# Softmax row sums from a column of ones in the value product, and output accumulators split by tiles over two PSUM banks

## The edit

The latents' high part gets a 65th column of ones, so that the value product yields each row's sum beside its 64 outputs, and the exponential no longer accumulates. The accumulators of both heads now share two banks by row tile: tiles 7, 6, 0, 5, 1 in bank 6 and tiles 4, 2, 3 in bank 7. So reciprocal and normalisation are done in two halves per head. The entries at which the sums are turned and transferred, and at which the weights are folded, are moved, folding uses two banks in place of one, and the folding weights are loaded during the first head of the pair that folds them.

```diff
-HEAD_START, HEAD_END = (0, NE // 2), (NE // 2 - 2, NE - 2)
+ORDER = [i for tiles in TILES for i in tiles]
+HALVES = ((0, 5), (5, 8))
+HALF_START, HALF_END = ((0, 3), (6, 9)), ((2, 4), (8, 10))
+KO = KL + 1
...
-INVERT_AT, NORM_AT = (9, 2), (10, 3)
-SUMS_AT = {"pe": (6, 9), "act": (6, 8), "dve": (7, 9)}
-FOLD_AT = {"pe": (1, 3), "act": (1, 3), "dve": (2, 4)}
+INVERT_AT, NORM_AT = ((7, 9), (1, 3)), ((8, 10), (2, 4))
+SUMS_AT = {"pe": (5, 7), "act": (5, 7), "dve": (6, 7)}
+FOLD_AT = {"pe": (9, 11), "act": (9, 11), "dve": (9, 11)}
...
-SUMS_BANK, FOLD_BANK = 7, 6
+HALF_BANK, SUMS_BANK, FOLD_BANKS = (6, 7), 7, (6, 7)
...
+    def half_of(h):
+
+        lo, hi = HALVES[h]
+        return ps[:, HALF_BANK[h], 0:(hi - lo) * KO].rearrange("p (i c) -> p i c", i=hi - lo)
...
-                    if fold and a == 1:
+                    if fold and a == 0:
                         if n == 0:
-                            sp.wait_ge(late_lo, p * 2 + 2)
-                        load_part(p + (EARLY + 1), n)
+                            sp.wait_ge(late_lo, p * 2)
+                        load_part(p + EARLY, n)
...
+            pool.memset(lat_h[:, at, KL:KO], 1.0)
...
-                                     ACT.Exp, bias=nmax[:, k:k + 1], accum_out=rsum[:, a, i:i + 1])
+                                     ACT.Exp, bias=nmax[:, k:k + 1])
...
+        def invert(b, p, a, h):
+
+            lo, hi = HALVES[h]
+            dve.wait_ge(weighed, s_no(b, p, HALF_END[a][h]) + 1)
+            dve.reciprocal(rinv[:, a, lo:hi], half_of(h)[:, :, KL]).then_inc(rinv_ready, 1)
+
+        def normalise(b, p, a, h):
+
+            lo, hi = HALVES[h]
+            dve.wait_ge(rinv_ready, half_no(b, p, a, h) + 1)
             dve.scalar_tensor_tensor(
-                out=on[:, :, a * KL:(a + 1) * KL], in0=ps[:, 6 + a, :].rearrange("p (i c) -> p i c", i=NT), scalar=OSCALE / PSCALE,
-                in1=rinv[:, a, :].rearrange("p (i o) -> p i o", o=1).broadcast_to([P, NT, KL]),
+                out=on[:, lo:hi, a * KL:(a + 1) * KL], in0=half_of(h)[:, :, 0:KL], scalar=OSCALE,
+                in1=rinv[:, a, lo:hi].rearrange("p (i o) -> p i o", o=1).broadcast_to([P, hi - lo, KL]),
                 op0=ALU.mult, op1=ALU.mult).then_inc(o_ready, 1)
...
-            if e == HEAD_START[a] and not (first and b == 0):
-                pe.wait_ge(o_ready, p * 2 + (a + b * NH - 1))
-            if e == HEAD_START[0] and fold:
+            for h in range(2):
+                if e == HALF_START[a][h] and (a or not (first and b == 0)):
+                    pe.wait_ge(o_ready, half_no(b, p, a, h) - 1)
+            if e == HALF_START[0][1] and not first:
+                pe.wait_ge(sums_lo, p * 2 + b * 2 * PAIRS)
+            if e == HALF_START[1][0] and fold:
+                pe.wait_ge(late_lo, p * 2 + 1)
+            if e == HALF_START[1][1] and fold:
                 pe.wait_ge(late_lo, p * 2 + 2)
-            if e == HEAD_START[1] and not first:
-                pe.wait_ge(sums_lo, p * 2 + b * 2 * PAIRS)
...
-                out = ps[:, 6 + a, i * KL:(i + 1) * KL]
+                at = ORDER.index(i)
+                h = int(at >= HALVES[1][0])
+                out = half_of(h)[:, at - HALVES[h][0], :]
                 hi, lo = turned[j][:, k, :], turned[j][:, n + k, :]
                 pe.matmul(out, hi, lat_h[:, blk, :], start=(blk == 0), stop=False)
-                pe.matmul(out, hi, lat_l[:, blk, :], start=False, stop=False)
+                pe.matmul(out[:, 0:KL], hi, lat_l[:, blk, :], start=False, stop=False)
                 ins = pe.matmul(out, lo, lat_h[:, blk, :], start=False, stop=(blk == i))
...
                 if fold and e == FOLD_AT["pe"][0]:
                     pe.wait_ge(late_loaded, p * 80 + 80)
-                    if first:
-                        pe.wait_ge(q_copied, b * NH + 2)
-                    else:
-                        pe.wait_ge(o_ready, p * 2 + (b * NH - 1))
-                    fold_queries(late, FOLD_BANK).then_inc(late_folded, 1)
+                    pe.wait_ge(o_ready, half_no(b, p, 0, 0) + 1)
+                    fold_queries(late, FOLD_BANKS[0]).then_inc(late_folded, 1)
                 if fold and e == FOLD_AT["pe"][1]:
-                    pe.wait_ge(late_lo, p * 2 + 1)
-                    fold_values(late, FOLD_BANK).then_inc(late_folded, 1)
+                    pe.wait_ge(o_ready, half_no(b, p, 0, 1) + 1)
+                    fold_values(late, FOLD_BANKS[1]).then_inc(late_folded, 1)
```

More of the change, by code:

```diff
@@ L139, in build @@
     akT_h, akT_l = (akT[:, n * 3 * SEQ:(n + 1) * 3 * SEQ].rearrange("p (a s) -> p a s", a=3) for n in range(2))
-    lat = sb("lat", [P, 2 * NT * KL], F16)
-    lat_h, lat_l = (lat[:, n * NT * KL:(n + 1) * NT * KL].rearrange("p (j c) -> p j c", j=NT) for n in range(2))
+    lat = sb("lat", [P, NT * (KO + KL)], F16)
+    lat_h, lat_l = (x.rearrange("p (j c) -> p j c", j=NT) for x in (lat[:, 0:NT * KO], lat[:, NT * KO:]))
     eps_ln, eps_rms, eps_wo, eps_z = (sb(n, [P, 1]) for n in ("eps_ln", "eps_rms", "eps_wo", "eps_z"))
@@ L150, in build @@
     nmax = sb("nmax", [P, 2 * NT])
-    rsum = sb("rsum", [P, 2, NT])
     rinv = sb("rinv", [P, 2, NT])
@@ L233, in build @@
     pgT_h, pgT_l, pz = carve(akT.bitcast(F32), PG * GC * P // 2, PG * GC * P // 2, PG * HID)
-    pxT_l = lat.bitcast(F32)
+    pxT_l = lat[:, 0:2 * PG * HID // 2].bitcast(F32)
     pxn, pg, pz = (tiles(x, PG) for x in (pxn, pg, pz))
@@ L300, in head_no, with half_no @@
         return p * 2 + (b * NH + a)
+    def half_no(b, p, a, h):
+        return p * 4 + (b * 4 * PAIRS + 2 * a + h)
+    def half_of(h):
+        lo, hi = HALVES[h]
+        return ps[:, HALF_BANK[h], 0:(hi - lo) * KO].rearrange("p (i c) -> p i c", i=hi - lo)
     def ring_of(e):
@@ L407, in pairs @@
         def pairs(b):
-            some_pairs(b, 0, 1, b == 0)
+            some_pairs(b, 0, 1, False)
             if b:
@@ L428, in pairs @@
             sp.wait_ge(weights_stored, 5 * 16)
-            some_pairs(b, 8, LATE - 1, True)
-            some_pairs(b, LATE - 1, PAIRS, False)
+            some_pairs(b, 8, LATE, True)
+            some_pairs(b, LATE, PAIRS, False)
         for b in range(BATCH):
@@ L523, in split_latents @@
             pool.wait_ge(a_rows, t * GROUP + GROUP)
-            pool.tensor_tensor(lat_h[:, at, :], kk[:, :, 0:KL], one.rearrange("p (j c) -> p j c", j=1)
+            pool.memset(lat_h[:, at, KL:KO], 1.0)
+            pool.tensor_tensor(lat_h[:, at, 0:KL], kk[:, :, 0:KL], one.rearrange("p (j c) -> p j c", j=1)
                                .broadcast_to([P, GROUP, KL]), ALU.mult).then_inc(lat_high, 1)
             pool.wait_ge(lat_high, t + 1)
-            pool.tensor_tensor(lat_l[:, at, :], kk[:, :, 0:KL], lat_h[:, at, :], ALU.subtract).then_inc(lat_made, 1)
+            pool.tensor_tensor(lat_l[:, at, :], kk[:, :, 0:KL], lat_h[:, at, 0:KL], ALU.subtract).then_inc(lat_made, 1)
             pool.wait_ge(lat_made, t + 1)
@@ L740, in pair @@
                     act.wait_ge(late_folded, p * 2 + 1)
-                    fold_queries(p + EARLY, late, FOLD_BANK).then_inc(late_hi, 1)
+                    fold_queries(p + EARLY, late, FOLD_BANKS[0]).then_inc(late_hi, 1)
                 if fold and e == FOLD_AT["act"][1]:
                     act.wait_ge(late_folded, p * 2 + 2)
-                    fold_values(p + EARLY, FOLD_BANK).then_inc(late_hi, 1)
+                    fold_values(p + EARLY, FOLD_BANKS[1]).then_inc(late_hi, 1)
                 if e in SUMS_AT["act"] and not first:
@@ L1014, in pair @@
                     low_part(b, p, e - 1)
[L1015 to L1022, removed]
+                for h in range(2):
+                    if e == INVERT_AT[1][h] and not first:
+                        invert(b, p - 1, 1, h)
+                    if e == NORM_AT[1][h] and not first:
+                        normalise(b, p - 1, 1, h)
+                    if e == INVERT_AT[0][h]:
+                        invert(b, p, 0, h)
+                    if e == NORM_AT[0][h]:
+                        normalise(b, p, 0, h)
                 if e in SUMS_AT["dve"] and not first:
@@ L1026, in pair @@
                     dve.wait_ge(late_hi, p * 2 + 1)
-                    fold_queries(p + EARLY, late, FOLD_BANK).then_inc(late_lo, 1)
+                    fold_queries(p + EARLY, late, FOLD_BANKS[0]).then_inc(late_lo, 1)
                 if fold and e == FOLD_AT["dve"][1]:
                     dve.wait_ge(late_hi, p * 2 + 2)
-                    fold_values(p + EARLY, FOLD_BANK).then_inc(late_lo, 1)
+                    fold_values(p + EARLY, FOLD_BANKS[1]).then_inc(late_lo, 1)
         def layernorm(chain, var_ready, rstd_ready, n, rows, eps):
@@ L1145, in _ @@
             each_pair(dve, b, lambda *of: pair(b, *of))
-            invert(b, PAIRS - 1, 1)
-            normalise(b, PAIRS - 1, 1)
+            for h in range(2):
+                invert(b, PAIRS - 1, 1, h)
+                normalise(b, PAIRS - 1, 1, h)
             last_sums(b)
@@ L1243, in issue @@
                 return
```

(21 more changed lines are left out.)

## What the kernel has to compute

```python
q = rms_norm(x @ wq_a.T, q_norm_w) @ wq_b.T              # 32 heads, 128 + 64 (rotary)
kv = x @ wkv_a.T                                         # 64 latents + 64 rotary
scores = (einsum('bshd,bthd->bhst', q_nope, k_nope)
          + einsum('bshd,btd->bhst', q_pe, k_pe)) * scale
scores = where(causal, scores, finfo.min)
probs = softmax(scores, axis=-1)
out = einsum('bhst,bthd->bshd', probs, v).reshape(b, s, NH * V_DIM)
return out @ wo.T
```

## Where the time went without the edit

| | |
|---|---|
| median of 3 runs | 1552.01 us (1551.18 to 1559.9) |
| profiled execution | 1564.35 us, span 1562.6 us |
| busy share of the span | PE 82%, DVE 71%, ACT 63%, POOL 50% |
| 300 to 600 us (batch 0) | PE 237.85, DVE 238.19, ACT 227.05, POOL 179.41 us busy, granted TensorE clock 0.91 |
| 1080 to 1380 us (mostly batch 1's attention) | PE 247.34, DVE 245.08, ACT 250.24, POOL 198.70 us busy, granted clock 0.95 |
| L711 ACT exponential | x512, mean 715 ns (up to 1088 ns for 1024 columns) |
| L718 ACT copy of the high part | x320, mean 938 ns |
| L945 DVE maximum | x512, mean 749 ns |
| L1001 DVE low part | x320, mean 1115 ns |
| L970 DVE reciprocal, 128x8; L976 DVE normalisation, 128x512 | 193 ns; 680 ns |
| L511, L512, L514, L516, L518 POOL, the rotation of one query | mean 2355, 2358, 2345, 1896, 2127 ns |
| L1301, L1302, L1303 PE value product, 64 columns each | x2304 each, 240.9 us busy each |

### Its profile

How to read it: one execution, slowest core, us unless ns; L and a number is a source line. 1 busy time by engine, 2 the same in 40 slices (tenths; PEclk the granted TensorE clock), 3 DMA queues, 4 the chain that set the end, 5 groups by cost and what they waited for, 6 DMA issues and landing times.

```text
span 1562.6 us, 35876 instructions
## 1 busy us (share of the span) xinstructions
PE 1283.7 (82%) x12848; PEld 772.3 (49%) x12848; DVE 1114.2 (71%) x1856; ACT 983.6 (63%) x1931; POOL 774.9 (50%) x408
## 2 busy tenths in 40 slices
PE   6677777888777778789997788888888888889996
PEld 4344444455444445445545355555545554554553
DVE  6677777777788778535558678778887888735555
ACT  5677777677777778411125688888888888731111
POOL 3367777766566666201001467667776767600000
PEclk9799998888899999899998899999999999999998
DMA  5587878787777779730011487878777877961000
GB/s 177 138 146 152 184 152 175 142 181 148 148 155 155 155 150 151 123 146 1 14 68 35 79 158 143 154 138 159 151 153 137 160 144 146 154 160 47 14 13 27
DMA packets 635622, 196.65 MB, mean 126 GB/s; under 512 B 613040, under 2 KB 622384, under 8 KB 634800
## 3 DMA queue, kind: packets, MB, share of 16 engines
q1 hardware_dynamic: 635568, 195.95, 60.7%
HBM read 37.36 MB, written 7.50 MB: 29 GB/s over the span
## 4 chain that ended last, share of the span: by engine, by line
issue 30%; PE 29%; DVE 16%; ACT 11%; SPq 8%; POOL 3%; DMA 3%; DVEq 0%; ACTq 0%; POOLq 0%
DVE nmax L945 6%; PE ps L1270 6%; ACT ps L711 5%; ACT work L718 4%; PE ps L1255 4%; SPq L375 4%; PE ps L1259 4%; PE ps L1258 4%; SPq L372 3%; DVE work L1001 3%; DMA big<-in_wqp 2%; PE ps L1301 2%; PE ps L1167 2%; PE ps L1303 2%; PE ps L1302 2%
## 5 line engine op out<-in xcount | busy, mean ns | idle before, releaser
L945 DVE TENSOR_REDUCE nmax<-ps 128x1 f32<-128x1024 f32 (+7 forms) x512 | 367.5, 749 | 173.4 <-PE ps L1259 172.8
L711 ACT ACTIVATE ps<-ps,nmax 128x1024 f32<-128x1024 f32 (+7 forms) x512 | 365.5, 715 | 165.0 <-DVE nmax L945 164.6
L1001 DVE SCALAR_TENSOR_TENSOR work<-ps,work 128x1024 f16<-128x1024 f32 (+1 forms) x320 | 356.8, 1115 | 49.4 <-ACT work L718 42.8
L511 POOL TENSOR_TENSOR work<-work,sin_d 64x1024 f32<-64x1024 f32 x62 | 146.0, 2355 | 356.9 <-DVE work L965 315.3
L718 ACT ACTIVATE work<-ps 128x1024 f16<-128x1024 f32 (+1 forms) x320 | 300.1, 938 | 36.2 <-ACT ps L711 0.4
L1255 PE MATMUL ps<-akT,work 128*128 128x512 f16 (+3 forms) x768 | 258.9, 337 | 46.7 <-DVE work L1001 37.1
L1258 PE MATMUL ps<-akT,work 128*128 128x512 f16 (+3 forms) x768 | 258.2, 336 | 0.0
L1259 PE MATMUL ps<-akT,work 128*128 128x512 f16 (+3 forms) x768 | 258.0, 336 | 0.0
L1301 PE MATMUL ps<-lat,work 128*128 128x64 f16 x2304 | 240.9, 195 | 15.4 <-DMA work<-work 4.9
L1302 PE MATMUL ps<-lat,work 128*128 128x64 f16 x2304 | 240.9, 195 | 0.0
L1303 PE MATMUL ps<-lat,work 128*128 128x64 f16 x2304 | 240.9, 195 | 0.0
(11 more groups left out here) (161 smaller groups left out, 2155.0 us busy)
## 6 DMA issues: line engine op xcount, KB each, us to landing
work<-work SPq DMA_TRANSPOSE x640, 3.2
big<-in_wot SPq DMA_DIRECT2D x14, 512.0 KB, 4.4
big<-in_x SPq DMA_DIRECT2D x4, 1024.0 KB, 6.5
work<-in_x SPq DMA_DIRECT2D x8, 512.0 KB, 5.2
work<-split_weights SPq DMA_DIRECT2D x2, 2048.0 KB, 13.7
out<-work SPq DMA_DIRECT2D x8, 512.0 KB, 2.8
big<-in_wqn SPq DMA_DIRECT2D x14, 256.0 KB, 2.8
work<-split_weights SPq DMA_DIRECT2D x2, 1184.0 KB, 8.3
```

The lines of the kernel that those rows point to most:

```text
L711: ins = act.activation(scores_of(e)[:, lo:hi], scores_of(e)[:, lo:hi], ACT.Exp, bias=nmax[:, k:k + 1], accum_out=rsum[:, a, i:i + 1])
L945: ins = dve.tensor_reduce(nmax[:, k:k + 1], scores_of(e)[:, lo:hi], AX_X, ALU.max, negate=True)
L1001: dve.scalar_tensor_tensor(out=parts[j][:, cols:2 * cols], in0=scores_of(e)[:, 0:cols], scalar=PSCALE, in1=parts[j][:, 0:cols], op0=ALU.mu ...
```

## On the chip

New time over old: 1.0413, so slower.

The changed kernel took 1620.36 us (median of 4 runs, 1615.85 to 1621.53) against 1555.03 us before (the median of the three runs above, 1552.01 us, with a fourth of 1558.06 us): ratio 1.0413, 95% interval 1.0372 to 1.0454. It is 65 us slower, outside the forecast range of 1526 to 1586 us.

A forecast was written before the change was run, and what follows sets the result against it. With no engine full, GpSimd's query loop was taken to hold a pair to at least 29.6 of 30.5 us; plus 18 us without folding and minus 11 us with it gave plus 7, 1559 us; forecast 1558 us, 1526 to 1586.

The forecast's parts named there:

- GpSimd's loop: Attention: two query rotations on GpSimd make at least 29.6 us of a 30.5 us pair; vanished reads return under 15 us.
- VectorE stalls 1.6 us for ScalarE: Second transfer of head sums, same entry: ScalarE needs 2.9 us after the maximum, VectorE has 1.3 us of work.
- The vanished reads repay about half of it: Pairs without folding: reads removed from ScalarE offset half of VectorE's stall, leaving plus 1 us in 18 pairs, plus 18 us.
- The missing term of TensorE's wait: Value products into bank 7: the forecast held no term for TensorE waiting on the second transfer of the sums.
- a column of ones at nearly nothing on TensorE: Value products: one added column in 65 was claimed to cost nearly nothing on TensorE.
- The missing term of the clock: TensorE: the forecast held no term for its granted clock falling.
- The moved folding of the weights: First batch's 14 folding pairs: earlier load and two banks, less VectorE's waits of about 2 us per entry; minus 11 us.
- The strongest way to the other side: Folds hide entirely in the new slots, giving back 3 us in each of 14 pairs; sums' stall absorbed; 1510 us.

## Review

### Why the prediction was wrong

The forecast was 1558 us, unchanged within 1%; measured were 1620.36 us, 65 us (4.1%) slower than before.

**The main cause.** VectorE's second transfer of the head sums was moved into the same entry as ScalarE's, and TensorE's first product into the bank that this transfer reads was moved to the entry behind it. In each of the 30 pairs with a transfer VectorE stands still for ScalarE (1.83 us on average) and TensorE for VectorE (2.8 to 2.95 us in 28 of them, 2.4 us in two), with the next scores queued behind the wait. With bank 7 needed one entry later (split of 7 tiles and 1) and the transfer one entry later on VectorE, the number of instructions kept, the kernel took 1540.1 us. That is 80 us less, and 0.8% faster than the kernel before.

**Neither wait could be judged alone.** With the split alone the kernel took 1621.3 us, with the later transfer alone 1645.9 us. The three engines form a ring over three slots. A stand of VectorE delays the low parts and so TensorE's next scores (TensorE waits 1.79 us for a low part with the split alone); a stand of TensorE delays the scores and so VectorE's maxima (1.22 us in the changed kernel, 2.41 us with the later transfer alone). Taking one stand away left the other as long or longer: 1.96 us of VectorE's in place of 1.86 with the split alone, 3.79 us of TensorE's in place of 2.91 with the later transfer alone. That both act through the same ring is argued from these waits; the four times do not show it by themselves, since the granted clock differs among the four kernels as well.

Point by point:

- *GpSimd's loop, which rotates the queries of the two heads of a pair, sets a floor of 29.6 us to it, so the vanished accumulator reads bring little.* The floor held: in every kernel of this study the undisturbed heads stay at 15.0 us. The reads' size was not: their rows of 205 ns overlap the exponentials, and without them ScalarE's busy time fell by 53 us, 1.7 us per pair in place of 3.3. With the accumulation left out of the kernel before, they brought 5 us in all. The bound on them (at most 0.9 us in each of 18 pairs without folding, "under 15 us", where the product is 16) was drawn from a pair of 30.5 us at the full clock; the mean of the second batch was 31.6 us. In the kernel without the two waits the reads were worth 21 us, above the bound: 17.6 us of it in the second batch, of which 3 us are heads at the full clock (15.5 against 15.3 us), and the rest goes with the clock, as 12 of 28 heads met its lower level with the reads and 5 without.
- *VectorE stalls 1.6 us for ScalarE in the entry where both make the second transfer.* Right in mechanism and near in size: 1.86 us in the trace. But the stall was charged to the 18 pairs without folding only, and it came in all 30 pairs that have a transfer (54.9 us).
- *The vanished reads repay about half of it, net plus 1 us per pair, plus 18 us.* This is the step that failed. The second batch went from 473.9 to 508.2 us, 34 us in 15 pairs, or 2.3 us per pair in place of 1 (31.6 to 33.9 us), and the first batch, for which the sum had a gain, lost 18 us. Of a repayment the traces show nothing: ScalarE has 253 us of idle time before its exponentials in place of 165. And the sum lacked two terms altogether.
- *The missing term of TensorE's wait,* put at nothing. The diff shows it: the wait on the transfers moved from the start of the second head to the first product into bank 7, three entries into the first head. The forecast priced a column of ones at nearly nothing on TensorE, rightly, and stopped there. The wait cost some 2.9 us of idle TensorE in each of the 30 pairs, and behind it 1.22 us more of VectorE in the pair from 1215.73 us. The transfer reads 128x512, the whole bank, so the first 195 of its columns, which the products fill, are among those it reads. The Trainium skill, "PSUM — Partial Sum Buffer", section "PSUM bank collisions raise a hardware error", says that two engines may not be in one bank and quadrant at once even at different columns. No run here tried to share the bank.
- *The missing term of the clock,* also put at nothing. After the 2.91 us of idle time TensorE's granted clock was 0.50, 1.2 GHz, in the head from 1215.73 us, and 512-column matmuls came 0.41 to 0.42 us apart in place of 0.21 us. The Trainium skill, "TensorE: Matmul & The Clock Gate", section "What's actually happening", lists two states of this clock, 1.2 and 2.4 GHz; the rows of 0.50 and 1.00 and the two distances agree. The fall did not come each time: of 14 heads with this wait in the second batch, three kept the full clock and took 17.4 us, eleven met the lower level and took 18.5 to 19.2 us, and such a head took 15.5 us before the change. So the waits cost 1.9 us a head by themselves, by estimate 27 of the 34 us that the second batch lost. The lower clock adds 1.1 to 1.8 us where it comes, but it came in the kernel before too (heads of 16.2 to 17.3 us), so that its net part is the smaller one. Filling the idle time with 40 matmuls of no use made the changed kernel 16 us faster (1604.3 us), although it added 2.41 us of work to each pair; nearly all of it, 16.6 us, was in the first batch, where the mean granted clock rose from 0.92 to 0.96.
- *The moved folding of the weights gives back 0.8 us in each of 14 pairs.* Partly right. (The parts, 4.9 less twice 2, make 0.9.) Between 300 and 600 us the waits for the weights' load and for the one folding bank, 39.2 us, are gone, but TensorE has two new ones of 20.5 us: its products into bank 6 wait for VectorE's folding part (13.2 us in 8) and the value folding for the normalisation (7.3 us in 7). VectorE now waits for ScalarE inside both folding entries, 2.5 and 2.2 us each (19.7 us in 8 and 15.2 us in 7 waits), where about 2 had been forecast. The first batch, which has the folding, took 18 us longer after the change and 12 us less than before once the two waits were gone; with the accumulator reads put back as well it took 10 us less (552.5 against 562.5 us), where the forecast had 11. So folding is not where the time went. Its own gain, apart from the rest of the schedule, was not measured.
- *The strongest way to the other side* was put as faster, 1510 us, by folds that hide entirely and a stall that is absorbed. It did not happen: the stall was not absorbed, and TensorE's wait of 2.9 us came on top of it.

### What to carry to other kernels

In a ring of engines over a few slots, moving a small transfer by one entry can matter more than removing work of an engine off the ring's bound: here accumulator reads that filled some 50 us of ScalarE's time were worth 5 to 21 us, and the place of one 0.7 us transfer and of one bank 80 us. When a buffer is shared in a new way, find for every engine its first use after the hand-over and count what stands in the in-order queue behind that wait; a producer and a consumer in the same entry make the consumer wait for the rest of the producer's whole entry (1.86 us here). Where two waits may close the same ring, remove them together before judging either. And before putting all of a loss down to a wait, compare repeats of it in one trace at either granted clock: here they took 17.4 us and up to 19.2 us.

### What the runs showed of the hardware

- The same idle time of TensorE was followed by either clock. In the second batch of the changed kernel, 512-column matmuls behind 2.91 us of it came 0.40 to 0.43 us apart in 11 of 14 heads and 0.21 to 0.22 us apart in three; with the later transfer alone, behind 3.79 us of it, the lower level came in 8 of 14 and the full clock in six. In the kernel before, pieces of 0.52 and 1.97 us left the clock at 1.00 in the head from 1207.80 us, and the head from 1142.39 us, with the same two pieces, had a mean of 0.90. The length of the gap alone does not decide it in these traces.
- Extra matmuls can make a kernel faster: 40 of 128 columns, 2.41 us, per pair gave 16 us in all.
- An accumulator read of ScalarE shows 204 ns, but overlaps the instructions beside it: 512 of them add up to 104 us, and leaving them out took 53 us off ScalarE's busy time in one kernel and 49 us in another.
- A value product of 65 columns costs what one of 64 does: means of 199 and 197 ns against 196 ns in the same trace.
